# One pipelined program for weights, projection and the first preparation of a scan; attention's loads issued by two engines

### What is the reference?

```python
xn = _layernorm(x)                                   # 4 x 1024 x 128
h = _layernorm(xn, ln_g, ln_b)
# state-space branch, once forward (m1) and once on the reversed h (m2)
x, z = split(h @ Win)                                # 128 channels each
x = silu(causal_conv4(x, Wconv) + bconv)
dbc = x @ Wx                                         # 4 + 16 + 16 rows
dt = softplus(dbc[:4] @ Wdt + bdt)
h_t = exp(dt * A) * h_(t-1) + dt * B * x             # 16 states, scanned over 1024 tokens
y = ((h_t . C) + Dp * x) * silu(z)
out = gelu(concat(y1 @ Wout1, y2 @ Wout2) + xn)
# attention branch, 16 heads of 8
q, k, v = split(xn @ W_qkv)
sim = mean over heads of cos(q, q_g);  pos = (sim - min) / (max - min) > 0.9
a = softmax over the keys of the token's own class (plus 5 register tokens) of q k / sqrt(8)
g = silu((a @ v) @ W_proj + b_proj);  x = x + s * g
```

### What does the change do?

`phase_prepare`, the batch loop of `phase_project` and the first preparation of `phase_mamba` become one Block, `phase_front`, in which every engine has the four batches in its own program and tiles shared by batches are guarded by semaphores. The second normalisation's scale is worked out from the first one's variance on GpSimd. The square of q moves from ScalarE to GpSimd, and root, reciprocal and sum of the similarities are done once for all batches. The preparation helpers move unchanged to `half_round`, and their tiles now live from the front to the end of the state-space stage. In attention the key-tile memsets go into GpSimd's own program of the main Block, and half the heads' loads of the first maxima are issued by ScalarE.

```diff
-def phase_prepare(nc, d, keep):
...
-def token_norm(ve, S, src, out, stats, mv, rstd, n):
...
-def inverse_root(nc, po, S, mv, tmp, mhalf, rstd, n):
...
-def phase_project(nc, d, keep):
...
+def phase_front(nc, d, keep):
...
+        with nc.Block() as block:
+            @block.sync
+            def _(sp):
+                for b in range(B):
+                    sp.dma_start(K["x_tok"][:, b, :, :], d["x"][b:b + 1, :, :].rearrange("b (t p) c -> p (b t) c", p=P)).then_inc(S[f"x{b}"], 16)
+                for dst, src in M["loads"]:
+                    sp.dma_start(dst, src).then_inc(M["in"], 16)
+                for b in range(B):
+                    sp.wait_ge(S["vout"], 2 * b + 2)
+                    sp.dma_start(d["v_tiles"][b:b + 1, :, :].rearrange("o p n -> p (o n)"),
+                                 v_b[b % 2][:, :, :, :].rearrange("p t h e -> p (t h e)")).then_inc(S[f"v{b % 2}"], 16)
+                    for i, name in enumerate(("q_parts", "k_parts")):
+                        sp.wait_ge(S["lo"], 2 * b + i + 1)
+                        sp.dma_start(d[name][b:b + 1, :, :, :].rearrange("o s p t -> p (o s) t"), parts[b % 2][i][:, :, :])\
+                          .then_inc(S[f"qk{b % 2}"], 16)
+                    if b == 2:
+                        prepare_sp(sp, 0, 7)
+                for i in range(2):
+                    sp.wait_ge(S[f"v{i}"], 32)
+                    sp.wait_ge(S[f"qk{i}"], 64)
+                sp.wait_ge(Sm["rowput"], 16)
+
+            @block.scalar
+            def _(ac):
...
+                def take_x(b):
+                    ac.wait_ge(S["xturn"], b + 1)
+                    ac.activation(K["xn_T"][:, cols(b)], turned[:, :], ACT.Copy).then_inc(S["xT"], 1)
+
+                take_x(0)
+                for b in range(B):
+                    sp_q, sp_k = parts[b % 2]
+                    ac.wait_ge(S["qmm"], b + 1)
+                    if b:
+                        ac.wait_ge(S["dots"], b)
+                    ac.activation(q_f[:, :], p_q[:, :], ACT.Copy).then_inc(S["qf"], 1)
+                    if b:
+                        ac.wait_ge(S["lo"], 2 * b - 1)
+                    ac.activation(qk_s[:, 0, :], p_q[:, :], ACT.Copy, scale=float(AD) ** -0.5).then_inc(S["qf"], 1)
+                    ac.wait_ge(S["qf"], 2 * b + 2)
+                    if b >= 2:
+                        ac.wait_ge(S[f"qk{b % 2}"], 32)
+                    ac.activation(sp_q[:, 0, :], qk_s[:, 0, :], ACT.Copy).then_inc(S["hi"], 1)
+                    ac.wait_ge(S["kmm"], b + 1)
+                    if b:
+                        ac.wait_ge(S["lo"], 2 * b)
+                    ac.activation(qk_s[:, 1, :], p_k[:, :], ACT.Copy).then_inc(S["ks"], 1)
+                    if b == 2:
+                        prepare_ac(ac, 0, 6)
+                    if b == 3:
+                        prepare_ac(ac, 0, 8)
+                    ac.wait_ge(S["ks"], b + 1)
+                    ac.activation(sp_k[:, 0, :], qk_s[:, 1, :], ACT.Copy).then_inc(S["hi"], 1)
+                    ac.wait_ge(S["hturn"], b + 1)
+                    if b == 0:
+                        ac.wait_ge(S["load"], 16 * NLOAD)
+                    ac.activation(K["h_T"][:, cols(b)], turned[:, :], ACT.Identity, bias=K["ln"][:, 1:2], scale=K["ln"][:, 0:1])\
+                      .then_inc(S["hT"], 1)
+                    for i, part in enumerate((sp_q, sp_k)):
+                        ac.wait_ge(S["res"], 2 * b + i + 1)
+                        ac.activation(part[:, 1, :], qk_s[:, i, :], ACT.Copy).then_inc(S["mid"], 1)
+                    if b + 1 < B:
+                        take_x(b + 1)
+                    if b == 0:
+                        ac.wait_ge(M["in"], 16 * len(M["loads"]))
+                    if b == 1:
+                        prepare_ac(ac, 0, 4)
+                    if b == 2:
+                        prepare_ac(ac, 0, 7)
+                ac.activation(M["a_neg"][:, :, :], M["a_log"][:, :, :], ACT.Exp).then_inc(Sm["expA"], 1)
+                for n in (9, 10, 11):
+                    prepare_ac(ac, 0, n)
+                ac.wait_ge(S["ndout"], B)
+                ac.activation(rn[:, :, :, :], nd[:, :, :, 0, :], ACT.Sqrt).then_inc(S["root"], 1)
+
+            @block.tensor
+            def _(pe):
+                def turn_x(b):
+                    pe.wait_ge(S["xnorm"], NT * (b + 1))
+                    if b:
+                        pe.wait_ge(S["hT"], b)
+                    for t in range(NT):
+                        mm = pe.transpose(turned[:, t * P:(t + 1) * P], xn_b[:, t, :], K["ident"][:, :])
+                    mm.then_inc(S["xturn"], 1)
+
+                pe.wait_ge(S["load"], 16 * NLOAD)
+                turn_x(0)
+                for b in range(B):
+                    pe.wait_ge(S["xT"], b + 1)
...
+                    for h in range(2):
+                        at = b * L + h * HALF
+                        mm = pe.matmul(p_q[:, h * HALF:(h + 1) * HALF], K["wqk"][:, 0, :], K["xn_T"][:, at:at + HALF], start=True, stop=True)
+                    mm.then_inc(S["qmm"], 1)
+                    if b:
+                        pe.wait_ge(S["ndout"], b)
+                    else:
+                        pe.wait_ge(S["sq"], 1)
+                        pe.matmul(z[:, 0:1], K["same_head"][:, :], g_col[:, 1:2], start=True, stop=True).then_inc(S["nrm"], 1)
+                    for h in range(2):
+                        at = b * L + h * HALF
+                        mm = pe.matmul(p_k[:, h * HALF:(h + 1) * HALF], K["wqk"][:, 1, :], K["xn_T"][:, at:at + HALF], start=True, stop=True)
+                    mm.then_inc(S["kmm"], 1)
+                    if b == 2:
+                        prepare_pe(pe, 0, 5)
+                    if b == 3:
+                        prepare_pe(pe, 0, 7)
+                    pe.wait_ge(S["hnorm"], NT * (b + 1))
+                    for t in range(NT):
+                        mm = pe.transpose(turned[:, t * P:(t + 1) * P], h_b[:, t, :], K["ident"][:, :])
+                    mm.then_inc(S["hturn"], 1)
+                    pe.wait_ge(S["qf"], 2 * b + 2)
+                    for t in range(NT):
+                        at = b * L + t * P
+                        mm = pe.matmul(p_q[:, t * P:(t + 1) * P], K["xn_T"][:, at:at + P], K["wqkv"][:, 2, :], start=True, stop=True)
+                    mm.then_inc(S["vmm"], 1)
+                    if b + 1 < B:
+                        turn_x(b + 1)
+                    pe.wait_ge(S["ks"], b + 1)
+                    pe.wait_ge(S["qsq"], b + 1)
+                    if b == 0:
+                        pe.wait_ge(S["dir"], 1)
+                    for t in range(NT):
+                        pe.matmul(p_k[:, (2 * t) * AH:(2 * t + 1) * AH], q_sq[:, t * P:(t + 1) * P], K["head_of"][:, :], start=True, stop=True)
+                        mm = pe.matmul(p_k[:, (2 * t + 1) * AH:(2 * t + 2) * AH], q_f[:, t * P:(t + 1) * P], K["gdir"][:, :], start=True, stop=True)
+                    mm.then_inc(S["dots"], 1)
+                    if b == 1:
+                        for n in range(DC):
+                            prepare_pe(pe, 0, n)
+                    if b == 2:
+                        pe.wait_ge(Sm["wb"], 4)
+                        prepare_pe(pe, 0, 6)
+                prepare_pe(pe, 0, 9)
+
+            @block.vector
+            def _(ve):
+                def measure(b):
+                    ve.wait_ge(S[f"x{b}"], 16)
+                    for t in range(NT):
+                        ve.bn_stats(stats[:, b, t, :], K["x_tok"][:, b, t, :]).then_inc(S["stat"], 1)
+                    ve.wait_ge(S["stat"], NT * (b + 1))
+                    for t in range(NT):
+                        ve.bn_aggr(mv[:, b, t, :], stats[:, b, t, :]).then_inc(S["aggr"], 1)
+
+                def normalise(b, out, scale, ready, turns, done):
+                    ve.wait_ge(S["aggr"], NT * (b + 1))
+                    ve.wait_ge(S[ready], b + 1)
+                    if b:
+                        ve.wait_ge(S[turns], b)
+                    for t in range(NT):
+                        ve.tensor_scalar(out[:, t, :], K["x_tok"][:, b, t, :], mv[:, b, t, 0:1], scale[:, b, t:t + 1],
+                                         ALU.subtract, ALU.mult).then_inc(S[done], 1)
+
+                xn = lambda b: normalise(b, xn_b, rstd, "rstd", "xturn", "xnorm")
+                hn = lambda b: normalise(b, h_b, both, "both", "hturn", "hnorm")
+
+                def take(b):
+                    ve.wait_ge(S["vmm"], b + 1)
+                    ve.wait_ge(S["vset"], 4 if b % 2 else 2)
+                    if b >= 2:
+                        ve.wait_ge(S[f"v{b % 2}"], 16)
...
+                    for i, part in enumerate(parts[b % 2]):
+                        ve.wait_ge(S["hi"], 2 * b + i + 1)
+                        ve.tensor_tensor(qk_s[:, i, :], qk_s[:, i, :], part[:, 0, :], ALU.subtract).then_inc(S["res"], 1)
+                    for i, part in enumerate(parts[b % 2]):
```

(143 more changed lines are left out.)

493 lines of the change are left out of this document (186 added, 307 removed).

### What does the profiler show before the change?

The page is one execution under the profiler, slowest core; times in us unless marked ns, Lnnn a source line. Parts: engine busy times, 40 slices in busy tenths (PEclk is TensorE's granted clock), DMA queues, the critical chain, the costliest instruction groups (busy, mean ns, idle before and its releaser), DMA issues. The chain is left out here.

```text
span 2661.6 us, 37886 instructions
## 1 busy us (share of the span) xinstructions
PE 2174.4 (82%) x13669; PEld 1058.0 (40%) x13700; DVE 1784.0 (67%) x2257; ACT 1530.3 (57%) x2209; POOL 886.9 (33%) x704
## 2 busy tenths in 40 slices
PE   2447889997238999999999975999995788869998
PEld 1323333332002222222222222566664666646666
DVE  3527999999266888888888818776752999931111
ACT  2337665665006777777777772545553999953333
POOL 2217888888400000000000005342320788840000
PEclk8668999999658999999999997999997999979999
DMA  3222444344030121111211003000003000000000
GB/s 112 110 90 109 148 144 145 129 164 149 27 106 27 51 69 43 56 61 45 61 56 44 1 3 78 1 2 1 1 2 79 1 1 1 1 1 5 9 9 13
DMA packets 70972, 143.33 MB, mean 54 GB/s; under 512 B 28128, under 2 KB 37128, under 8 KB 67208
## 3 DMA queue, kind: packets, MB, share of 16 engines
q1 hardware_dynamic: 70792, 140.97, 16.1%
HBM read 122.51 MB, written 17.99 MB: 53 GB/s over the span
## 5 line engine op out<-in xcount | busy, mean ns | idle before, releaser
L680 ACT ACTIVATE b_probs<-b_score 128x512 f32<-128x512 f32 x1056 | 557.6, 605 | 325.0 <-PE b_score L619 311.1
L710 DVE TENSOR_REDUCE b_mpart<-b_small 128x2 f32<-128x1024 f32 x512 | 603.5, 1222 | 190.6 <-PE b_small L595 189.4
L619 PE MATMUL b_score<-b_q,b_k 77*128 77x512 bf16 x1024 | 320.1, 387 | 36.9 <-DMA b_qx<-b_mparts 33.0
L1106 POOL TENSOR_TENSOR m_hc<-m_hs,m_crow 128x1024 f32<-128x1024 f32 x128 | 300.4, 2356 | 83.2 <-DVE m_hs L1077 63.6
L1077 DVE TENSOR_TENSOR_SCAN m_hs<-m_da,m_bb 128x1024 f32<-128x1024 f32 x128 | 292.7, 2287 | 15.5 <-issue 9.0
L595 PE MATMUL b_small<-b_km,b_qm 50*128 50x512 bf16 x1024 | 208.4, 404 | 57.4 <-DMA b_qm<-q_mask 38.4
L992 PE MATMUL m_y<-m_hc,ident 128*128 128x512 f32 x512 | 246.5, 606 | 3.4 <-POOL m_hc L1106 3.0
L759 POOL CAST b_mparts<-b_mrow 33x128 bf16<-33x128 f32 x16 | 4.5, 283 | 605.4 <-DVE b_mrow L722 605.4
L1031 ACT ACTIVATE m_da<-m_dt,m_aneg 128x1024 f32<-128x1024 f32 x128 | 143.7, 1146 | 89.0 <-DVE m_hs L1077 88.4
L595 PEld LDWEIGHTS b_small<-b_km,b_qm 50*128 50x128 bf16 x1024 | 49.1, 93 | 360.8 <-issue 244.7
L1072 DVE TENSOR_TENSOR m_bb<-m_dtx,m_bb 128x1024 f32<-128x1024 f32 x128 | 155.0, 1211 | 46.3 <-POOL m_dtx L933 42.2
(11 more groups left out here) (280 smaller groups left out, 3642.6 us busy)
## 6 DMA issues: line engine op xcount, KB each, us to landing
m_crow<-bc_rows SPq DMA_DIRECT2D x128, 512.0 KB, 3.7
b_k<-k_parts SPq DMA_DIRECT2D x48, 192.0 KB
b_q<-q_parts SPq DMA_DIRECT2D x144, 64.0 KB
v_tiles<-a_vb SPq DMA_DIRECT2D x4, 2048.0 KB, 6.3
b_v<-v_tiles SPq DMA_DIRECT2D x2, 2048.0 KB, 8.5
xn_T<-v_tiles SPq DMA_DIRECT2D x2, 2048.0 KB, 9.0
q_parts<-a_spq SPq DMA_DIRECT2D x4, 768.0 KB, 3.8
k_parts<-a_spk SPq DMA_DIRECT2D x4, 768.0 KB, 5.3
```

The source lines that it names most:

```text
L619: mm = pe.matmul(out[:, :], kb[g][0:ROWS, j, t * P:(t + 1) * P], qb[g][0:ROWS, j, h * HALF:(h + 1) * HALF], start=True, stop=True)
L680: ac.activation(probs[:, m % 8, :], score[m % 3][:, :], ACT.Exp).then_inc(S["score_read"], 1)
L710: ve.tensor_reduce(mpart[:, s2, i:i + NT + 1:NT, h], src[:, :].rearrange("p (i n) -> p i n", i=2), AX.X, ALU.max).then_inc(S["small_read"], 1)
L1106: nc.gpsimd.tensor_tensor(hc[:, k % TRIO, :], hs[:, k % TRIO, :], c_row[:, k % RING, :], ALU.mult).then_inc(S["hc"], 1)
```

### What were the times without the change?

| what | us |
|---|---|
| median of 3 runs (range) | 2665.82 (2665.48 to 2666.82) |
| the profiled execution's own time | 2663.74 |
| its span | 2661.6 |
| PE / DVE / ACT / POOL busy | 2174.4 / 1784.0 / 1530.3 / 886.9 |
| first instruction of the mask stage on VectorE | 152.50 |
| first convolution product of half-round 0 on TensorE | 175.72 |
| last product of the state-space stage (`mo_T`) ends | 691.65 |
| first attention product | 726.54 |

### What was expected?

The prediction took the kernel before the scan to be bound by latency, not by an engine. From 2666 us it took 68 us for an earlier first scan and 23 us in attention: 2575 us, range 2557 to 2600 us.

### Did it help?

The kernel now needs 4.0% less time.

| | before | changed |
|---|---|---|
| median us (range), 4 runs each | 2665.82 (2665.48 to 2666.82) | 2561.41 (2557.81 to 2564.95) |
| ratio, 95% interval | | 0.9603 (0.9592 to 0.9614) |
| profiled execution's own time, span | 2663.74, 2661.6 | 2564.95, 2563.1 |

What follows compares the result with a forecast made beforehand.

Steps and rivals of the forecast that it cites:

- About 17 to 18 us for a batch: Front: the time one pipelined batch takes, where each batch of the projection took 33.3 us before.
- The chain: Front, one batch: transposed x copied, q, k, h and v products, v copied out, residuals, next transposed x; 17 to 18 us.
- The front ends near 120 us, and the mask stage begins at about 124 us: Front's end: mask stage at about 124 instead of 152.5 us, shifting the state-space stage by 28 us.
- 17 us of preparation products: Front: about 17 us for the preparation's products, now standing between the four batches in TensorE's order.
- the sum: Whole kernel: 2666 - 68 (first scan earlier) - 23 (attention's start) = 2575 us.
- The preparation's 44 us shrink to 3 or 4 us: State-space stage, before the first scan: 44 us of preparation become 3 or 4 us for first decay and spread.
- a tail: End of the front: some 14 us of Exp, Ln, SiLU and root with table loads, and three GpSimd products.
- The scan's own pace is untouched: State-space stage: the first scan comes about 68 us earlier, and the scans' own pace does not change.
- 23 us, all on the path: Attention's start: 15 us from memsets beside the issuing, 8 us from half the first 28 loads on ScalarE's queue.
- The feared loss: Attention: TensorE's clock falls from 0.96 to about 0.88, costing 109 us, about 2684 us; slower by over 0.2%: chance 0.02.

### Why was the prediction right, and where its sizes were off?

The prediction was 2575 us with a range of 2557 to 2600; the change measured 2561.41 us, 104.4 us faster where 91 were forecast.

**The main cause.** Before, the front and the first preparation were chains of waits between engines, not bound by any of them: in a batch of 32 to 33 us TensorE was busy 13.2 to 14.6 us and VectorE 17.3 us. The change shortened these chains, about 83 of the 104 us. With attention alone put back the kernel still took 2585.24 us (2577.13 to 2590.27) against 2668.65. About 20 to 23 us are attention's start.

**What the 83 us are made of.** The prediction spoke of pipelining only. With the batches one after another and the preparation put back the kernel took 2602.81 us against 2667.11 before the change, so 64 us stay, 22 of them attention's. The other roughly 42 us need neither overlap nor hiding. The trace of that variant has 36.7 of them ahead of the mask stage (115.79 instead of 152.50 us): the first copy of transposed x comes at 18.92 instead of 32.68 us (13.8 us), as statistics start at about 5 us when the first x has landed and no longer behind a whole program of loads, and a batch takes 24.6 us instead of 32.7 (24.4 us over three batches); 1.4 us are given back behind the fourth copy, where the root of all batches now stands. Another 3.4 us are that the kernel before took 2667.11 us beside this variant and 2663.74 us in its profile. In each batch of before, root, reciprocal and sum (2.9 us) and the end of one Block and the start of the next (4.6 to 5.0 us) stood behind the last copy of the similarities. The first batch of before:

```profile
47.82 0.42 DVE L271 COPY a_nd<-a_pq 128x256 f32<-128x256 f32 x1
...
50.88 0.29 DVE L279 TENSOR_REDUCE sim<-a_dn 128x128 f32 x1
56.12 1.65 DVE L181 BATCH_NORM_STATS2 a_stats<-x_tok 128x6 f32 x8 [4.95 <-PEq L95]
```

In the variant the next statistics follow the copy without a gap, which accounts for 7.6 to 7.9 of the 8.1 us a batch. That is read from the trace; no run put the root or the Block ends back alone. Hiding the preparation is worth 22 to 25 us (2584.88 against 2562.64, and 2602.81 against 2577.75), overlapping the batches 15 to 18 us (2577.75 against 2562.64, and 2602.81 against 2584.88).

**"About 17 to 18 us for a batch."** Measured 16.0 and 14.8 us for the two batches without preparation work in them, and 15.8, 14.4 and 13.8 us with the preparation put back. The chain was the right one; its length was too long by 1 to 4 us a batch. In reading its first rows the prediction also took 3.78 us for the q and k projection together: the row is the q product's alone, and the k product takes 1.88 to 2.84 us more.

**"The front ends near 120 us, and the mask stage begins at about 124 us."** This is the term that was mis-sized: the mask stage began at 112.0 us (112.0 to 115.7 us in the four profiles of this front). From the first copy of x to the front's last product, 87 us were forecast (four batches of 17.5 us and 17 us of preparation products) and 73.9 us passed. Two things made the difference. The batches were shorter than forecast even where TensorE's products were slow, as just said. And in the last two batches the q and k products took 1.88 us each; at the lengths of the second batch (3.78 and 2.87 us) the four would have taken 5.8 us more. Of the 12 us the clock is thus about half, by this estimate; where the fourth batch's q product took 3.12 and 3.01 us, the mask stage began at 115.7 and 115.1 us.

What raised the clock is seen by comparing runs. In the third batch the q product took 1.88 us in all four profiles of this front, where it stands right behind the preparation's convolution; with the preparation put back it took 3.20 us, with the batches one after another 3.24, with both 3.78, and 3.78 in the kernel before. In the fourth batch it took 1.88, 1.88, 3.12 and 3.01 us against 3.40 to 3.78. The Trainium skill, page "TensorE: Matmul & The Clock Gate", section "Loop structure matters more than you think", says that whether products run warm is decided by the loop nest, dense work keeping the engine at its high level. The trace agrees in the third batch (1.88 us with the denser order, 3.20 to 3.78 without), but not throughout: from 50.0 to 54.3 and from 74.0 to 81.0 us TensorE was busy without a gap, the clock having fallen while it ran products of 128x16 elements, and the granted clock was 0.53 and 0.51, near the lower of its two levels (1.2 and 2.4 GHz).

**Where the 13 us went.** At the mask stage the changed kernel was 12.5 us further ahead than the sum had it, and 3.1 us more at the first scan. The scan stage gave 5.7 us of this back, attention 1.5 us and the part behind the first score 0.9 us; 7.5 us are left in the profiles. Of the rest 5.6 us are only that the profiled execution of the changed kernel was the slowest of its runs and that of the kernel before a fast one. That the total came nearer than the front and the first scan did (15.6 us off) is luck: the scan stage, which the sum held unchanged, gave part of the error back.

**"The preparation's 44 us shrink to 3 or 4 us."** From the start of the mask stage to the first scan it was 58.1 us and is 15.0 us, 43.1 less where 40 were forecast. But hiding was not free: with the preparation put back the mask stage began at 88.0 us, so woven in it costs the front 24 us (to 28 us in the slower profiles). The prediction had this cost in its sum (17 us of products and a tail) and was right to.

**"The scan's own pace is untouched."** Not quite: the stage took 486.7 us instead of 481.0 from its first scan product. The reads of C can only be issued when the stage begins, and the first of them was used 9.9 us later, while before the change they ran beside the preparation; with the preparation put back the stage took 480.4 us. The first seven scans took 28.3 to 30.4 us in all five profiles with the preparation in the front and 25.4 to 25.6 us in the three without. One of the five had 481.4 us for the whole stage, the others 486.1 to 488.0, so part of the 5.7 us varies between executions. No run moved the reads of C alone.

**"23 us, all on the path" in attention.** Measured 21.5 us at the first score (113.95 to 92.5 us behind the end of the stage before): 15 us for the memset Block and 6.5 us for the second issuing engine (2.7 to 6.6 us over the profiles), where 15 and 8 were forecast. With the loads given back to SyncE alone the kernel took 2568.03 us, 5 to 7 us more. All 28 loads take SyncE 15.7 us; the 14 that stay with it take 8.9 us beside ScalarE's 14, not half, as a single issue got slightly longer, and the list became 6.7 us shorter. On the second issuing engine the Trainium skill, page "DMA: Bandwidth & Descriptors", section "Issuing engines are not separate DMA queues", says that issuing from several engines saves only the time that a sequencer spends on issuing. That is what the trace shows: it paid here because SyncE issued without a pause for over 80 us ahead of the first score.

**The feared loss did not come.** The strongest way to a slower kernel was a lower granted clock in attention. Over the scores it was 0.99 before and 0.99 after. In two of the variants it fell for a short time near the end of the scores (0.91 and 0.94 over the last 57 us), which cost them a few us.

### What carries over to other kernels?

Where a stage is a chain between engines, list what stands in each turn of it: here the ends of Blocks, a root done per batch instead of once, and loads ahead of the first work were most of about 42 us, more than overlapping the batches (15 to 18 us) or hiding the preparation (22 to 25 us). Work hidden in a chain is not free when it stands in an in-order engine ahead of the chain's next step: 43 us hidden cost 24. Price TensorE's products in a denser program at both clock levels, look at more than one profile before a few us in a front are put down to anything, and when a stage starts earlier ask which of its reads used to run beside the work that was moved away.

### What did the runs show of the hardware?

Some VectorE operations stretch beside certain GpSimd operations. In the changed kernel the normalisation of one batch (eight tiles) took 2.11 us at 16.56 us but 3.77 us at 26.02 us, when GpSimd squared q:

```profile
16.56 2.11 DVE L894 TENSOR_SCALAR a_xnb<-x_tok,a_mv,a_rstd 128x128 f32<-128x128 f32 x8
...
26.02 3.77 DVE L894 TENSOR_SCALAR a_xnb<-x_tok,a_mv,a_rstd 128x128 f32<-128x128 f32 x8
```

One of the eight took nearly all of the difference:

```profile
26.79 1.97 DVE L894 TENSOR_SCALAR a_xnb<-x_tok,a_mv,a_rstd 128x128 f32<-128x128 f32 x1
```

```profile
26.79 1.89 POOL L989 TENSOR_TENSOR a_qsq<-a_qf 128x1024 f32<-128x1024 f32 x1
```

In the variant with serial batches a product of 128x16 elements on VectorE, 0.23 us elsewhere, started at 24.53 us and took until GpSimd's squaring ended at 26.26 us:

```profile
24.53 1.75 DVE L931 TENSOR_SCALAR gdir<-head_of,a_gcol 128x16 f32<-128x16 f32 x1
```

```profile
24.34 1.92 POOL L985 TENSOR_TENSOR a_qsq<-a_qf 128x1024 f32<-128x1024 f32 x1
```

The Trainium skill, page "SBUF — State Buffer", section "SBUF: two separate sides", describes the port pair that the two engines share as an exclusive lock, which whichever starts first holds for its whole instruction; on VectorE's side it counts operations in a two-port mode and, against a GpSimd operation that reads SBUF, those with two inputs there. The traces agree for the squaring: VectorE's operation waits to the end of GpSimd's (1.7 and 1.5 us more than elsewhere), it is not slowed in proportion. They do not show it for every GpSimd operation: beside GpSimd's power of 128x8 elements (1.73 us from 17.05 us) the normalisation kept its 2.11 us. Moving the square of q from ScalarE (1.06 us) to GpSimd (1.89 us) therefore blocked VectorE when the two met, in the first two batches; in the last two VectorE was idle, and after both meetings TensorE's next wait was for ScalarE (1.31 us before 31.95 us and 1.03 us before 47.98 us), not for the delayed normalisation.
